# Row maxima and scores on pairs of 64-row tiles, the maxima kept on the chip

### What is the reference?

```python
x = x + attn(layernorm(x))       # per head: Q, K get rotary position terms; then
    scores = einsum('bhsd,bhtd->bhst', Q, K) / sqrt(8)
    scores = where(causal, scores, -inf)
    out = einsum('bhst,bhtd->bhsd', softmax(scores), V)      # then W_O
x = x + experts(layernorm(x))    # top 4 of 32 by router, plus a shared expert
```

### What does the change do?

A matmul of the max pass and of the scores now contracts 64 rows (two heads). Two of them, on rows 0 to 63 and 64 to 127, write two neighbouring banks. The query tile holds two heads side by side instead of four. Max steps take 64 queries and always 512 keys, 40 steps in place of 80, and VectorE reduces both banks in one operation. The mask is added by TensorE: on the last chunk each of the two matmuls is followed by one that accumulates a matrix `spread` times the mask, both prepared by GpSimd. The two parts of the maxima are transposed by TensorE (two transposes a phase), and two VectorE operations a phase multiply them into their rows and add the queries, into a second tile `qsc`, which the scores read. DRAM and the DMA queue are no longer part of it. Scores, exp and the causal zeroing take two key tiles (a duo) at a time: 48 exps in place of 96, 32 causal steps in place of 64. The task orders of all engines are new; the first half's expert tasks of TensorE stand mostly behind the second half's last scores. All nine expert loads are issued at the start, one after another.

The diff, cut to its core; the four order lists and the shapes of the smaller buffers are left out:

```diff
-T_KCOS, T_KSIN, T_DIAG, T_MASK, T_IOTA, T_RW, T_RB, TWO_END = offsets(NT * DK, NT * DK, HG, CW, NE, NE, NE)
+T_KCOS, T_KSIN, T_DIAG, T_MASK, T_IOTA, T_RW, T_RB, TWO_END = offsets(NT * DK, NT * DK, 2, CW, NE, NE, NE)
 QBUF = 3
+SBUFS = 2
 LEAST = -3.0e38
-WIDE = 192
+SIDE = P // 2
 TILES = [NA] + [CT] * NJ
...
+DUOS = [(f, m) for f, (a, g) in enumerate(PHASES) for m in range(KEYS[a] // 2)]
+DIAG = [v for v, (f, m) in enumerate(DUOS) if 2 * m * STEP >= P * PHASES[f][0]]
+NDIAG = [sum(d <= v for d in DIAG) for v in range(len(DUOS))]
 MAXES = []
 for _f, (_a, _g) in enumerate(PHASES):
-    for _t in range(BPA):
-        _n = SEE * (BPA * _a + _t + 1)
-        for _c in range(-(-_n // CW)):
-            MAXES.append((_f, _t, _c, min(CW, _n - CW * _c), CW * (_c + 1) >= _n))
+    for _s in range(2):
+        _n = BPA // 2 * _a + _s + 1
+        for _c in range(_n):
+            MAXES.append((_f, _s, _c, _c + 1 == _n))
 FIRST_USE = {}
-for _q, (_f, _, _c, _, _) in enumerate(MAXES):
+for _q, (_f, _, _c, _) in enumerate(MAXES):
     FIRST_USE.setdefault((_c, PHASES[_f][1]), _q)
-LAST_CHUNKS = [q for q, m in enumerate(MAXES) if m[4]]
...
-    return dict(K=3, V=CT, dev=CT).get(task[0], 1)
+    return dict(K=3, V=CT, dev=CT, maxima=2).get(task[0], 1)
...
+TWO_BANKS = ("max", "scores")
 def ring_uses():
-    use, before = {}, {}
-    count = [0] * RING
+    use, before, free = {}, {}, {}
+    count, last = [0] * RING, [None] * RING
     for task in ORDER["pe"]:
         if task[0] not in IN_ACC:
-            use[task], before[task] = len(use), count[BANK[task]]
-            count[BANK[task]] += reads_of(task)
-    return use, before
-USE, BEFORE = ring_uses()
-def layer(nc, xq_in, xT_in, one_in, two_in, three_in, ew_in, maxima, out):
+            b = BANK[task]
+            mine = (b, b + 1) if task[0] in TWO_BANKS else (b,)
+            use[task], before[task] = len(use), count[b]
+            free[task] = sorted({last[k] for k in mine if last[k]})
+            count[b] += reads_of(task)
+            for k in mine:
+                last[k] = (b, count[b])
+    return use, before, free
+USE, BEFORE, FREE = ring_uses()
+def layer(nc, xq_in, xT_in, one_in, two_in, three_in, ew_in, out):
     with ExitStack() as ctx:
         def sb(name, shape, dt, to=ctx):
             return to.enter_context(nc.sbuf_tensor(name, shape, dt))
...
-        qbd = sb("qbd", [P, QBUF, BPA, HG, QB], F32R)
+        qbd = sb("qbd", [P, QBUF, BPA, 2, QB], F32R)
+        qsc = sb("qsc", [P, SBUFS, BPA, 2, QB], F32R)
         vext = sb("vext", [P, NT, NH, DK + 1], F32)
-        pmax = sb("pmax", [P, 2, BPA, NJ], F32)
-        negm = sb("negm", [P, 2, BPA], F32)
-        mhl = sb("mhl", [P, 2, ROWS], F32)
-        mturned = sb("mturned", [P, 2, ROWS], F32)
+        pmax = sb("pmax", [P, 2, 2, 2, NJ], F32)
+        negm = sb("negm", [P, 2, 2, 2], F32)
+        mhl = sb("mhl", [P, 2, 2, P], F32)
         ot = sb("ot", [P, 2, P], F32)
         rsum = sb("rsum", [P, HG], F32)
         attn = sb("attn", [P, NA, D], F32)
...
-            full = [P, BPA, HG, QB]
+            full = [P, BPA, 2, QB]
             return qbd[:, f % QBUF], q.unsqueeze(2).to_broadcast(full), diag.unsqueeze(1).unsqueeze(3).to_broadcast(full)
+        def two_banks(task):
+            return ring[:, BANK[task]:BANK[task] + 2]
+        def first_block(v):
+            f, m = DUOS[v]
+            return max(m - BPA * PHASES[f][0], 0)
...
-            def max_to_queries(f):
-                sp.wait_ge(s["mt_dve"], f + 1)
-                if f >= 2:
-                    sp.wait_ge(m_in_s[f % 2], 16 * (f // 2))
-                sp.dma_start(maxima[f % 2], mturned[:, f % 2]).then_inc(s["mt_out"], 16)
-                sp.wait_ge(s["mt_out"], 16 * (f + 1))
-                sp.dma_start(qbd[3 * DK:2 * ROWS:ROWS, f % QBUF].bitcast(F32),
-                             maxima[f % 2].rearrange("(h c) i -> c h i", h=HG)[0:2 * BPA].rearrange("(k t) h i -> k t h i", k=2)).then_inc(m_in_s[f % 2], 16)
...
-                    written(pool, "scores", START[f - QBUF + 1] - 1)
+                    taken(pool, "maxima", f - QBUF)
                 pool.tensor_tensor(*block_diagonal(f), ALU.mult).then_inc(s["qm_pool"], 1)
...
-            def causal(u):
-                taken(pool, "scores", u)
-                own = prob[:, u % NPROB, :, col0(u):col0(u) + STEP]
+            def mask_tables():
+                pool.wait_ge(s["two_in"], 16)
+                pool.tensor_copy(maskr[:], mask).then_inc(s["mask_pool"], 1)
+                pool.wait_ge(s["id_pool"], 2)
+                both = [ident[:, lo:lo + SIDE].rearrange("p (t i) -> p t i", t=2).unsqueeze(2).to_broadcast([P, 2, 2, QB]) for lo in (0, SIDE)]
+                pool.tensor_tensor(spread[:], *both, ALU.add).then_inc(s["mask_pool"], 1)
+            def causal(v):
+                taken(pool, "scores", v)
+                at = QB * first_block(v)
+                own = prob[:, 2 * v % NPROB:2 * v % NPROB + 2, :, at:at + QB]
                 pool.affine_select(out=own, in_=own, compare_op=ALU.is_ge, fill=0.0, base=NCORES - 1,
-                                   pattern=[[0, HG], [NCORES, STEP]], channel_multiplier=-1).then_inc(s["caus_pool"], 1)
+                                   pattern=[[-P, 2], [0, HG], [NCORES, QB]], channel_multiplier=-1).then_inc(s["caus_pool"], 1)
...
-            def exps(u):
-                written(act, "scores", u)
-                if OVER_XT <= u < NPROB:
+            def exps(v):
+                u = 2 * v
+                written(act, "scores", v)
+                if OVER_XT <= u + 1 < NPROB:
                     written(act, "V", NCH - 1)
                 if u >= NPROB:
-                    act.wait_ge(s["av_pe"], BATCH_OF[u - NPROB] + 1)
-                scores = bank("scores", u).rearrange("p (h q) -> p h q", h=HG)
-                act.activation(prob[:, u % NPROB, :, col0(u):], scores[:, :, col0(u):], ACT.Exp, scale=SCALE).then_inc(read_sem("scores", u), 1)
+                    act.wait_ge(s["av_pe"], BATCH_OF[u + 1 - NPROB] + 1)
+                at = QB * first_block(v)
+                scores = two_banks(("scores", v)).rearrange("p k (h j q) -> p (k h) j q", h=2, j=2)
+                probs = prob[:, u % NPROB:u % NPROB + 2].rearrange("p j h q -> p h j q")
+                act.activation(probs[:, :, :, at:], scores[:, :, :, at:], ACT.Exp, scale=SCALE).then_inc(read_sem("scores", v), 1)
...
-                if BEFORE[task]:
-                    pe.wait_ge(read_sem(*task), BEFORE[task])
+                for b, count in FREE[task]:
+                    pe.wait_ge(ring_rd[b], count)
...
             def max_step(q):
-                f, t, c, w, _ = MAXES[q]
+                f, half, c, last_chunk = MAXES[q]
                 g = PHASES[f][1]
-                if t == c == 0:
+                if half == c == 0:
                     pe.wait_ge(s["qm_pool"], f + 1)
                 if q == FIRST_USE[c, g]:
                     taken(pe, "rows", c + 1, g)
+                if q == 0:
+                    pe.wait_ge(s["mask_pool"], 2)
                 free("max", q)
-                last = mm(bank("max", q)[:, 0:w], qbd[:, f % QBUF, t].rearrange("p h i -> p (h i)"), kst[:, g, c * CW:c * CW + w])
+                to = two_banks(("max", q))
+                for k, lo in enumerate((0, SIDE)):
+                    last = mm(to[:, k], qbd[lo:lo + SIDE, f % QBUF, 2 * half:2 * half + 2].rearrange("p t h i -> p (t h i)"),
+                              kst[lo:lo + SIDE, g, c * CW:(c + 1) * CW], stop=not last_chunk)
+                if last_chunk:
+                    for k, lo in enumerate((0, SIDE)):
+                        last = mm(to[:, k], spread[lo:lo + SIDE].rearrange("p t h i -> p (t h i)"), maskr[lo:lo + SIDE], start=False)
                 last.then_inc(s["ring_pe"], 1)
-            def scores(u):
-                f, j = UNITS[u]
+            def turn_maxima(f):
+                pe.wait_ge(s["mh_dve"], 2 * (f + 1))
+                free("maxima", f)
+                for half in range(2):
+                    last = nc.tensor.transpose(bank("maxima", f)[:, half * P:(half + 1) * P], mhl[:, f % 2, half], ident)
+                last.then_inc(s["ring_pe"], 1)
+            def scores(v):
+                f, m = DUOS[v]
                 g = PHASES[f][1]
-                if j == 0:
-                    pe.wait_ge(m_in_s[f % 2], 16 * (f // 2 + 1))
-                free("scores", u)
-                t = min(col0(u), P - WIDE // HG) // QB
-                mm(bank("scores", u).rearrange("p (h t i) -> p h t i", h=HG, i=QB)[:, :, t:], kst[:, g, j * P:(j + 1) * P],
-                   qbd[:, f % QBUF, t:].rearrange("p t h i -> p h t i")).then_inc(s["ring_pe"], 1)
+                if m == 0:
+                    taken(pe, "maxima", f)
+                free("scores", v)
+                t = min(first_block(v), BPA - 2)
+                to = two_banks(("scores", v)).rearrange("p k (h j t i) -> p k h j t i", h=2, j=2, i=QB)
```

(75 more changed lines are left out.)

91 lines of the change are left out of this document (40 added, 51 removed).

### What does the profiler show before the change?

One profiled execution on the slowest core, in us unless ns is written; L12 is line 12 of the kernel. 1 busy time (PEld: TensorE's weight loads), 2 busy tenths in 40 slices (PEclk: granted clock), 3 DMA queues, 4 the chain that ended last, 5 costly groups with the idle time before them and its releaser, 6 DMA issues.

```text
span 134.8 us, 4699 instructions; the slowest of 8 cores (129.7 to 134.8 us)
## 1 busy us (share of the span) xinstructions
PE 126.1 (94%) x1724; PEld 102.4 (76%) x1724; DVE 99.9 (74%) x314; ACT 84.3 (63%) x232; POOL 56.0 (42%) x127
## 2 busy tenths in 40 slices
PE   5979999859989999699999999999999999999993
PEld 5868999637667888578887787777888797678782
DVE  5248999957779999699999989787533788544550
ACT  3138999935593975495689485659850367719420
POOL 7345866715763466004514101439940100089100
PEclk9999999995999999999999999999999999999999
DMA  3999991000000000610940570000000000000000
GB/s 108 191 259 327 339 324 49 4 7 5 0 9 5 6 5 5 194 47 5 309 166 5 165 307 0 10 1 7 0 5 0 5 2 5 0 0 7 0 24 19
DMA packets 4614, 9.87 MB, mean 73 GB/s; under 512 B 1776, under 2 KB 2800, under 8 KB 4592
## 3 DMA queue, kind: packets, MB, share of 16 engines
q1 hardware_dynamic: 4592, 9.57, 22.7%
HBM read 9.31 MB, written 0.26 MB: 71 GB/s over the span
## 4 chain that ended last, share of the span: by engine, by line
PE 80%; DMA 9%; DVE 3%; ACT 3%; POOL 2%; issue 1%; POOLq 0%
PE ring L757 54%; PE acc L757 14%; DMA maxima<-mturned 6%; PE ring L812 4%; DMA qbd<-maxima 3%; PE ring L767 2%; PE ring L995 2%; PE ring L952 2%; ACT prob L662 1%; ACT square L635 1%; POOL qbd L566 1%; DVE masked L1105 1%; PE ring L864 1%; POOL preq L558 1%; ACT preq L647 0%
## 5 line engine op out<-in xcount | busy, mean ns | idle before, releaser
L662 ACT ACTIVATE prob<-ring 128x512 f32<-128x512 f32 (+3 forms) x96 | 40.2, 480 | 15.7 <-PE ring L757 13.5
L757 PE MATMUL ring<-qbd,kst 128*128 128x512 f32 (+2 forms) x96 | 30.9, 388 | 3.4 <-DMA qbd<-maxima 3.2
L1108 DVE TENSOR_REDUCE pmax<-ring 128x1 f32<-128x512 f32 x48 | 31.6, 679 | 2.1 <-PE ring L757 1.9
L757 PE MATMUL ring<-kst,qbd 128*128 128x512 f32 (+1 forms) x80 | 26.3, 397 | 0.4 <-POOL qbd L566 0.4
L578 POOL TENSOR_SCALAR_AFFINE_SELECT prob<-prob 128x64 f32<-128x64 f32 x64 | 16.0, 263 | 25.3 <-ACT prob L662 24.0
L757 PEld LDWEIGHTS ring<-qbd,kst 128*128 128x128 f32 x96 | 17.2, 193 | 8.4 <-DMA qbd<-maxima 3.8
L1105 DVE CUSTOM_DVE_ANT_0 masked<-ring,two 128x256 f32<-128x256 f32 (+1 forms) x32 | 17.4, 550 | 2.9 <-PE ring L757 2.8
L757 PEld LDWEIGHTS acc<-prob,vext 128*9 128x9 f32 x768 | 16.0, 92 | 3.9 <-issue 1.9
L757 PE MATMUL acc<-prob,vext 128*9 128x128 f32 (+7 forms) x768 | 18.5, 246 | 0.0
L757 PEld LDWEIGHTS ring<-kst,qbd 128*128 128x128 f32 x80 | 13.9, 190 | 3.0 <-POOL qbd L566 0.6
L532 POOL TENSOR_TENSOR rstd<-veps,mhalf 128x4 f32<-128x4 f32 (+2 forms) x7 | 6.3, 905 | 16.8 <-DVE veps L1053 13.7
(11 more groups left out here) (172 smaller groups left out, 221.1 us busy)
## 6 DMA issues: line engine op xcount, KB each, us to landing
ew<-ew_in SPq DMA_DIRECT2D x9, 768.0 KB, 5.8
xT<-xT_in SPq DMA_DIRECT2D x4, 256.0 KB, 5.8
two<-two_in SPq DMA_DIRECT2D x1, 304.0 KB, 7.4
one<-one_in SPq DMA_DIRECT2D x1, 208.5 KB, 3.4
three<-three_in SPq DMA_DIRECT2D x1, 162.0 KB, 7.5
two<-two_in SPq DMA_DIRECT2D x1, 130.0 KB, 4.8
xq<-xq_in SPq DMA_DIRECT2D x1, 128.0 KB, 3.3
xT<-xT_in SPq DMA_DIRECT2D x1, 128.0 KB, 4.4
```

Source lines behind the costliest of these rows:

```text
L662: act.activation(prob[:, u % NPROB, :, col0(u):], scores[:, :, col0(u):], ACT.Exp, scale=SCALE).then_inc(read_sem("scores", u), 1)
L757: return nc.tensor.matmul(o, a, b, start=start, stop=stop, skip_group_check=True)
L1108: dve.tensor_reduce(found, bank("max", q)[:, 0:w], AX, ALU.max).then_inc(read_sem("max", q), 1)
```

### What were the times without the change?

| | before |
|---|---|
| median of 3 runs | 134.06 us (133.26 to 135.04) |
| the profiled execution, span of its slowest core | 134.8 us (cores 129.7 to 134.8) |
| TensorE matmul busy | 126.1 us, 94% |
| VectorE busy | 99.9 us, 74% |
| of it the 80 reductions of the max pass | 49.0 us (48 without mask 31.6, 32 with mask 17.4) |
| ScalarE busy | 84.3 us, 63% |
| GpSimd busy | 56.0 us, 42% |
| chain that ended last | TensorE 80%, DMA 9%, VectorE 3%, ScalarE 3% |

### What happened to the run time?

New time over old: 1.0267, so slower.

The kernel after takes 137.3 us against 134.3 us before (medians of 3 and 4 runs); the ratio is 1.0267, with a 95% interval of 1.0198 to 1.0335. It is slower, by 2% to 3.4%.

The account below looks back on a forecast made before the run. It took TensorE, then VectorE, to bound the attention. Of 11 us saved on TensorE it counted 8, plus 3 us for the DMA: 123 us predicted, range 117 to 132 us.

Parts of the forecast that it names:

- side-by-side matmuls overlap: Scores and max pass: two 64-row matmuls run at once; scores' 76 units become 38 (9.1 us saved), maxima's 72 become 56 (3.8 us).
- the 11 us of the prediction: TensorE in the attention: 9.1 us saved on scores and 3.8 us on maxima, less 2 us for sixteen turns of maxima.
- The fear that they would not overlap: Strongest way to slower: half-height matmuls run in turn, maxima cost 112 units instead of 72, 9.6 us more; time 143 us.
- 8 of the 11 us would arrive: Attention: of 11 us saved on TensorE, 8 us counted, the rest lost to VectorE's limit and moved expert work.
- VectorE hardly gains and becomes the limit of the maxima: Max pass: 40 reductions at 1.28 us or less replace 80 taking 49 us, plus sixteen additions under 0.41 us each.
- dropping the trip through DRAM brings 3 us: Before the scores: trip of 3.87 and 1.88 us on the chain, returning each phase, much already covered; 3 us counted.
- the expert work behind the attention: First-half expert work moves behind the attention, where TensorE is nearly full too; part of why 8 of 11 us count.

### Why was the prediction wrong?

**The cause.** The new kernel starts its scores 6.8 us later, and what it saves on TensorE hardly shortens what follows. On an undisturbed core the first phase's maxima are ready at 26.6 us instead of 21.6, and its first score matmul starts at 33.3 instead of 26.5 us. All that comes behind gains 1.4 us (102.1 against 103.4 us), so the core ends 5.4 us later, at 135.4 instead of 129.9 us. That a delay at the start arrives at the end in full is shown: two variants of the new lists that made the second phase's maxima 2.7 and 3.1 us later ended 2.7 and 3.4 us later. Whether other task lists could start this design as early as the old one was not shown; two reordered lists only ran into the next wait.

**That side-by-side matmuls overlap: right.** A 64-row pair takes TensorE as long as one 128-row matmul, also with the rest of the kernel held the same (0.34 us for the four score matmuls of a duo, 0.35 us for two full ones in their place). Between the first and the last maxima the streaming of the maxima, the mask, the scores and the turned maxima (columns at one a cycle of 2.4 GHz) fell from 26.6 to 18.2 us, and over the whole kernel by 9.8 us, near the 11 us of the prediction, which priced 512 columns at 0.24 us instead of 0.21. The fear that they would not overlap was without ground.

**That 8 of the 11 us would arrive: wrong, and this is the step that failed for the middle of the kernel.** The stretch from the first phase's maxima to the last phase's went from 58.1 to 57.0 us, although TensorE's streaming in it fell by 11.0 us: 8.4 by the change, and 2.6 by projections that now stand ahead of it. 10.0 us came back as time above streaming. There is no single limit behind it, which is why taking one away from the new kernel does little:

- 21 us less work for VectorE: 2.1 us off the stretch (54.9 us), 137.3 to 135.6 us in time.
- 2.6 us less streaming, without the mask: 0.4 us off (56.6 us), nothing at the end.
- 32 fewer changes of tile shape (one full-height matmul for each pair, which also drops a weight load): 0.8 us off (56.2 us), 137.3 to 137.1 us.
- Half work for VectorE and ScalarE: 4.6 us off (52.4 us), 137.3 to 133.5 us.
- The same, and one full-height matmul for each pair: 6.8 us off (50.2 us), 137.3 to 130.6 us.

TensorE, VectorE and ScalarE hand pairs of PSUM banks round a ring of seven, each engine in a fixed order; when one gets faster, it waits for the next. The kernel before was different: with both readers at half work its stretch only went from 58.1 to 56.4 us; TensorE was busy for 12.00 of 12 us in the middle of it, and 46.4 us of the stretch are streaming. The semaphores say how much of it was waiting: in the new kernel 7.0 of the 21.4 us above streaming passed before the release that the next matmul needed, in the old one 3.0 of 11.4 us (the whole gaps that hold such a wait add up to 10.5 and 3.6 us). So 4 to 7 of the 10 us that came back are waits for other engines, and 3 to 6 us stand in gaps without one, of which the changes of tile shape are a part. Why 15 us above streaming persist with light readers and no 64-row tiles was not separated further; that the fixed order of the lists causes them is only argued. The Trainium skill, TensorEngine Tiling (Array Packing), PSUM Bottleneck, says that tiling speeds up TensorE but not the evacuation of PSUM; the measured busy time agrees, 47.2 us for the new reductions against 49.0 us for the old.

**That VectorE hardly gains and becomes the limit of the maxima: half right.** From its first rotation to the last maxima its work went up, as these two stretches show (core 1, before and then after; columns as named):

```profile
core 1: us, PE busy (x) PEld busy (x) DVE busy (x) ACT busy (x) POOL busy (x), PEclk, DMA share, GB/s
8.50:79.90 71.40, 69.84 (x888) 56.96 (x891) 67.31 (x204) 54.35 (x150) 32.87 (x73) 1.00 0.34 113
```

```profile
8.70:83.60 74.90, 72.25 (x1033) 54.78 (x1036) 69.25 (x126) 51.00 (x107) 27.96 (x49) 1.00 0.32 106
```

It was busy 67.3 of 71.4 us and is now busy 69.3 of 74.9 us, although expert work was moved out of that stretch. The prediction expected VectorE to become the limit of the maxima, and took 3 us off the 11 for it and for the moved expert work together. A VectorE that is busy 94% of a stretch leaves about 4 us to be had there (71.4 less 67.3), whatever TensorE does, so the term was mis-sized. VectorE is however not the only limit: 21 us less of its work gave 2 us.

**That dropping the trip through DRAM brings 3 us: wrong, and of the other sign at the start.** From the first phase's maxima to its first scores the trip took 4.9 us and the way through VectorE and TensorE takes 6.8 us, as its small steps queue behind 1.2 us reductions and turned keys. In the second and third phase it is longer too (6.4 and 8.8 us against 5.6 and 7.8). Only from the fourth phase on is it shorter (in the last four 2.4 to 4.7 against 5.5 to 6.6 us), and there TensorE had other work to do meanwhile (it was busy for 12.00 of 12 us between 56 and 68 us). What came with the removal was not forecast: no core of the kernel after stands 2 us for a transfer, none lost clock in its profile, and its slowest core is 0.2 us above the median one. In the profile of the kernel before this margin was 4.5 us (134.8 against 130.3 us), and in its timed runs 0.9 to 3.4 us; so about 5 us on a core became 3 us in the time.

**What the prediction did not look at** is the new lists' head. They project all four chunks of keys before the first is turned, and rotate the last chunk before the second max step. All 68 matmuls of the projections now stand ahead of the first maxima, where 44 did; the other 24 are 2.6 us of streaming. The first maxima come 5.0 us later; with the last rotation put behind the maxima of two phases, and part of the projections behind the first max step, they were ready 2.4 us earlier, at 24.2 us. The expert loads, which the new kernel issues all at once at the start, do not explain it: no transfer stands on the chain that ends in the first maxima, and the projections' matmuls took 278 ns each against 275 before. The new lists were there to be read. The prediction named only the expert work behind the attention, which did cost something: from the attention's last transpose to the end it is 31.7 us instead of 30.0.

### What carries over to other kernels?

When two engines are each over 90% busy in a stretch, price a change by what is left of the other one, not by what it saves on the first; here 11 us of streaming taken off TensorE shortened the stretch by 1. Follow the first item through a reordered list before anything else: a late first item is paid in full at the end, while savings in the middle are absorbed. Before a slow transfer is replaced by steps on engines, put into the sum where these small steps stand in queues that hold 1.2 us operations. And compare how much work a new order puts ahead of the first item: 2.6 us of projections changed sides here and looked like a saving in the stretch they left.

### What did the runs show of the hardware?

A change between the 128-row, the 64-row and the 32-column shape leaves a gap: from one pair of 512 columns to the multiplication with V 0.32 us pass, where two such matmuls of one shape start 0.23 us apart. On average a change cost 0.18 us above streaming in the kernel after (11.2 us in 63), waits included, and 0.14 us in the kernel before. The Trainium skill, TensorEngine Tiling (Array Packing), Key Properties, says that a change of tiling mode drains the engine; the gaps in the trace fit that.

The granted clock of the kernel before's slowest core fell to about 0.8 after TensorE had stood for 2.15 us for the maxima of the first phase (24 to 28 us below), where other cores stood 0.6 to 0.7 us and kept 1.00:

```profile
...
core 6: us, PE busy (x) PEld busy (x) DVE busy (x) ACT busy (x) POOL busy (x), PEclk, DMA share, GB/s
...
24.00:28.00 4.00, 2.33 (x17) 1.77 (x15) 3.90 (x15) 2.73 (x10) 2.31 (x4) 1.00 0.01 1
28.00:32.00 4.00, 3.36 (x14) 2.54 (x15) 2.09 (x6) 2.22 (x6) 1.03 (x4) 0.81 0.04 6
32.00:36.00 4.00, 3.96 (x44) 2.62 (x43) 2.79 (x10) 1.69 (x6) 3.14 (x7) 0.76 0.02 4
36.00:40.00 4.00, 3.59 (x51) 2.95 (x52) 3.08 (x14) 3.79 (x10) 2.38 (x7) 1.00 0.04 6
...
```

Such an idle stretch does not always bring it down. In a variant of the new lists, with the last chunk's rotation behind the maxima of two phases, TensorE stood for 2.5 us on two cores; core 3 fell to 0.50, the lower of the two levels (1.2 GHz), for the whole of 32 to 36 us, and ended at 141.6 us, while core 2 kept its clock and ended at 138.7 us:

```profile
core 3: us, PE busy (x) PEld busy (x) DVE busy (x) ACT busy (x) POOL busy (x), PEclk, DMA share, GB/s
28.00:32.00 4.00, 1.49 (x11) 1.32 (x11) 3.31 (x6) 1.28 (x5) 2.07 (x3) 0.88 0.95 322
32.00:36.00 4.00, 4.00 (x19) 2.59 (x17) 1.41 (x2) 2.14 (x3) 1.61 (x2) 0.50 0.12 51
```

```profile
28.00:32.00 4.00, 1.50 (x15) 1.33 (x13) 3.02 (x6) 1.31 (x5) 2.06 (x3) 1.00 0.98 318
32.00:36.00 4.00, 3.91 (x30) 2.59 (x28) 3.03 (x6) 2.97 (x6) 1.67 (x2) 1.00 0.11 44
```
